# Two 1x1-convolution layers on 16 images: small sums, statistics and weight making moved to other steps, and the sums of squares moved from GpSimd to VectorE

**Trace summary.** How to read it: one execution, slowest core, us unless ns; L and a number is a source line. 1 busy time by engine, 2 the same in 40 slices (tenths; PEclk the granted TensorE clock), 3 DMA queues, 4 the chain that set the end, 5 groups by cost and what they waited for, 6 DMA issues and landing times.

```text
span 2759.8 us, 26991 instructions
## 1 busy us (share of the span) xinstructions
PE 2439.1 (88%) x10256; PEld 2011.5 (73%) x10256; DVE 1763.4 (64%) x1945; ACT 1361.1 (49%) x1419; POOL 676.2 (25%) x427
## 2 busy tenths in 40 slices
PE   2765889899989999899998999899988999989995
PEld 2554777788777887777786887778877777777784
DVE  6554557665677648676576666677576764766654
ACT  3543533566237643565435662366534654346631
POOL 0212320334002530143203331034301442033320
PEclk6887999899999999999998999999999999998998
DMA  5536575666576565765656666665557656575633
GB/s 212 194 110 231 186 245 194 233 216 237 191 251 231 181 228 170 284 216 186 232 194 240 218 239 199 212 231 210 207 194 272 225 166 232 194 278 195 218 139 115
DMA packets 172209, 579.88 MB, mean 210 GB/s; under 512 B 24112, under 2 KB 32560, under 8 KB 138800
## 3 DMA queue, kind: packets, MB, share of 16 engines
q1 hardware_dynamic: 148080, 530.96, 55.1%
q10 hardware_dynamic: 24000, 47.19, 4.8%
HBM read 506.36 MB, written 71.75 MB: 209 GB/s over the span
## 4 chain that ended last, share of the span: by engine, by line
PE 42%; DVE 22%; DMA 13%; POOL 7%; issue 7%; ACT 7%; SPq 1%; POOLq 0%; ACTq 0%; DVEq 0%
PE products L616 14%; PE products L618 13%; PE products L619 13%; POOL sqsum L882 6%; DMA r_dram<-scal 5%; DMA xs<-in_x 5%; DVE a_lo L922 4%; ACT a_hi L683 3%; DVE grp L945 3%; DVE grp L978 3%; DVE grp L964 2%; DVE ystat L984 2%; ACT sq L673 2%; DVE grp L954 2%; DVE xs L1050 1%
## 5 line engine op out<-in xcount | busy, mean ns | idle before, releaser
L616 PE MATMUL products<-a_hi,wr 128*128 128x512 f32 x3168 | 1294.9, 409 | 35.3 <-DVE grp L978 29.7
L618 PE MATMUL products<-a_hi,wr 128*128 128x512 f32 x3168 | 1275.4, 403 | 0.0
L619 PE MATMUL products<-a_lo,wr 128*128 128x512 f32 x3168 | 1272.5, 402 | 0.0
L922 DVE TENSOR_TENSOR a_lo<-grp,a_hi 128x1536 fp32r<-128x1536 f32 x288 | 511.4, 1776 | 553.4 <-ACT a_hi L683 553.3
L616 PEld LDWEIGHTS products<-a_hi,wr 128*128 128x128 f32 x3168 | 624.9, 197 | 170.3 <-issue 41.6
L683 ACT ACTIVATE a_hi<-grp 128x1536 fp32r<-128x1536 f32 x288 | 426.4, 1481 | 627.2 <-PE products L619 451.9
L619 PEld LDWEIGHTS products<-a_lo,wr 128*128 128x128 f32 x3168 | 620.3, 196 | 136.0
L618 PEld LDWEIGHTS products<-a_hi,wr 128*128 128x128 f32 x3168 | 623.0, 197 | 128.0
L882 POOL TENSOR_TENSOR sqsum<-sqsum,sq 128x512 f32<-128x512 f32 x256 | 484.4, 1892 | 184.1 <-ACT sq L673 169.0
L690 ACT ACTIVATE grp<-grp,vec 128x512 f32<-128x512 f32 x384 | 282.7, 805 | 243.0 <-DVE grp L964 243.0
L660 ACT ACTIVATE grp<-products,vec 128x512 f32<-128x512 f32 x384 | 249.4, 685 | 181.5 <-PE products L619 181.5
(11 more groups left out here) (72 smaller groups left out, 767.2 us busy)
## 6 DMA issues: line engine op xcount, KB each, us to landing
wr<-w_dram SPq DMA_DIRECT2D x249, 1152.0 KB, 6.3
grp<-in_x SPq DMA_DIRECT2D x64, 768.0 KB, 8.8
grp<-in_x SPq DMA_DIRECT2D x32, 1536.0 KB, 11.1
out<-grp ACTq DMA_DIRECT2D x60, 768.0 KB, 7.2
xs<-in_x SPq DMA_DIRECT2D x84, 512.0 KB, 4.8
xs<-in_L_conv_W SPq DMA_DIRECT2D x44, 384.0 KB, 5.6
bc<-r_dram SPq DMA_DIRECT2D x64, 256.0 KB, 5.1
w_dram<-grp SPq DMA_DIRECT2D x33, 384.0 KB, 2.8
```

Source lines behind the costliest of these rows:

```text
L616: nc.tensor.matmul(acc, hi, a_hi[:, a, c, :], start=(fresh and c == 0), stop=False, skip_group_check=True)
L618: nc.tensor.matmul(acc, lo, a_hi[:, a, c, :], start=False, stop=False, skip_group_check=True)
L619: mm = nc.tensor.matmul(acc, hi, a_lo[:, a, c, :], start=False, stop=(c == HALF - 1), skip_group_check=True)
L922: nc.vector.tensor_tensor(a_lo[:, m % OPS], operand(n, j), a_hi[:, m % OPS].bitcast(F32), ALU.subtract) \
```

**Timings so far.**

- median of 3 runs: 2756.87 us (2755.65 to 2759.37)
- profiled execution: 2761.58 us
- its span: 2759.8 us
- TensorE matmul busy: 2439.1 us, 88%
- VectorE busy: 1763.4 us, 64%
- ScalarE busy: 1361.1 us, 49%
- GpSimd busy: 676.2 us, 25%
- mean granted clock of TensorE: 0.92
- DMA: 579.88 MB, mean 210 GB/s

**Computes.**

```python
x = x + conv_block(_gn(x))   # h = gelu(LN(h W1 + b1)); h = gelu(LN(h W2 + b2)); h W3 + b3
#   LN: over the 768 channels of each point, with gamma and beta
x = x + se(_gn(x))           # x * clip((mean over points(x) W + b) / 6 + 0.5, 0, 1)
```

**Modification.**

- Every family of small sums gets counters of its own; the sums of the second normalisation (`gy`) go to the bank `turn`. In a step, they stand ahead of the second third of the matmuls, no longer ahead of the first; in jobs of role 0 and 5, the `gx` sums move from steps 1 and 2 to steps 2 and 3.
- The sums of squares are made by VectorE (`square_sum`); GpSimd makes four sums of weight blocks instead, and the first operand sum of job 0.
- The statistics of the next pair's first image are taken from its place in `grp`, not from a second load into `xs`.
- W1's preparation is interleaved with the first job. The turns of W2 are spread over jobs 0 and 1, into two banks, and the stores of the pieces have four stages.
- The loads of rstd, of means and of the squeeze weights, the output and the gates stand at other steps. The last image's means are spread by a TensorE product with a diagonal.

```diff
@@ small_at: (step, third of the step, key)
-        found += [(2, ("ln0", n - 1)), (3, ("ln1", n - 1))]
+        found += [(2, 1, ("ln0", n - 1)), (3, 1, ("ln1", n - 1))]
     if r == 5:
         if q + 1 < PAIRS:
-            found += [(1, ("gx1", 2 * q + 2)), (2, ("gx2", 2 * q + 2))]
-        found += [(2, ("yg1", 2 * q)), (3, ("yg2", 2 * q))]
+            found += [(2, 1, ("gx1", 2 * q + 2)), (3, 1, ("gx2", 2 * q + 2))]
+        found += [(2, 1, ("yg1", 2 * q)), (3, 1, ("yg2", 2 * q))]
     if r == 0:
-        found += [(1, ("gx1", 2 * q + 1)), (2, ("gx2", 2 * q + 1))]
+        first = 1 if q > 0 else 5
+        found += [(first, 1, ("gx1", 2 * q + 1)), (first + 1, 1, ("gx2", 2 * q + 1))]
...
+W2_TURN = {(0, 6, 2): (0, 1), (0, 7, 1): (2, 3), (1, 3, 2): (4, 5), (1, 4, 1): (6, 7), (1, 5, 1): (8, 9),
+           (1, 6, 2): (10, 11)}
+W2_MAKE = {(0, 7): (0, 3), (1, 1): (3, 7), (1, 4): (7, 10), (1, 5): (10, 14), (1, 6): (14, 17), (1, 7): (17, 21)}
+STAGES = 4
@@ tensor
             def ln_sum(n, tile):
-                pe.wait_ge(small_used, SMALL_NO[f"ln{tile}", n])
-                pe.wait_ge(sum_made, 2 * fasts(n) + tile + 1)
+                claim("small", ln_read, 2 * fasts(n) + tile + 1)
+                pe.wait_ge(sq_used, 4 * fasts(n) + tile + 3)
...
+            def gy_sum(im, second):
+                claim("turn", gy_read, 2 * im + 1 + second)
+                pe.wait_ge(yg_step, 2 * im + 1 + second)
+                src = gs[:, 1, 4:5] if second else gs[:, 1, 0:1]
+                nc.tensor.matmul(turn[:, 0:1], gmean[:], src, start=True, stop=True).then_inc(gy_made, 1)
@@ gpsimd
-            def add(n, no):
...
-                    op = nc.gpsimd.tensor_tensor(total, a, b, ALU.add)
-                    op.then_inc(pool_step, 1)
@@ vector
+            def square_sum(n, no):
+                tile = (0, 1, 0, 1)[no]
+                total, first = sqsum[:, tile, :], no < 2
+                dve.wait_ge(sq_ready, 4 * fasts(n) + no + 1)
+                if first:
+                    wait(dve, ln_made, 2 * fasts(n) + tile - 1)
+                terms = [(sq[:, 0, :], sq[:, 1, :]), (total, sq[:, 2, :])] if first else \
+                    [(total, sq[:, o, :]) for o in range(HALF)]
+                for s, (a, b) in enumerate(terms):
+                    wait(dve, sq_step, 10 * fasts(n) + (0, 2, 4, 7)[no] + s)
+                    op = nc.vector.tensor_tensor(total, a, b, ALU.add)
...
@@ vector, job_fast (steps 1 and 2)
                     if k == 1:
+                        if r == 0:
+                            x1(n - 1, 3)
                         t_sum(n, 2)
+                        if late:
+                            square_sum(n - 1, 2)
                         low(n, 2)
...
                     if k == 2:
                         t_sum(n, 3)
                         low(n, 3)
+                        if late:
+                            ln_var(n - 1, 0)
+                            square_sum(n - 1, 3)
```

More of the change, by code:

```diff
@@ L134, in small_at @@
+        found += [(first, 1, ("gx1", 2 * q + 1)), (first + 1, 1, ("gx2", 2 * q + 1))]
         if q > 0:
[L135 to L147, removed]
-W2_PIECES = ["W11", "W12", "W22", "S1", "S3", "S2", "S4"]
+            found += [(2, 1, ("yg1", 2 * q - 1)), (3, 1, ("yg2", 2 * q - 1))]
@@ L236, in stage, with half_at, xs_plane @@
         def stage(n):
[L238 to L246, removed]
+            place_ = m_all[:] if n % STAGES == 3 else xs[:, 2 * HC * (n % STAGES):2 * HC * (n % STAGES + 1)]
+            return place_.rearrange("p (h o) -> p h o", h=2)
+        def half_at(no):
+            return (small if no % 2 else turn)[:, 0:HC]
+        def xs_plane(t):
+            return xs[:, HW * (t % 2):HW * (t % 2 + 1)]
+        sq_flat = sq[:].rearrange("p t n -> p (t n)")
+        rows_a = [sq_flat[:, 0:C], sq_flat[:, C:2 * C], bc[:].rearrange("p a n -> p (a n)")[:, 0:C],
+                  sqsum[:].rearrange("p a n -> p (a n)")[:, 0:C], sq_flat[:, 0:C], sq_flat[:, C:2 * C]]
+        rows_b = [xs[:, HW * (r % 2):HW * (r % 2) + C] for r in range(T)]
         lw_all = rows(place(PAIRS, "Xa"))
         def lw_row(im, r):
-            if im == B - 1:
-                return lw_all[:, r, :]
             return rows_b[r] if im % 2 else rows_a[r]
@@ L267, in program @@
         m_loaded = sem("m_loaded")
-        stored = sem("stored")
+        end_stored = sem("end_stored")
+        sq_step = sem("sq_step")
+        stored = [sem(f"stored{h}") for h in range(2)]
         const_ready = sem("const_ready")
@@ L324, in wait_input @@
         def wait_input(eng, n, i):
-            if role(n) < 2:
-                eng.wait_ge(prepped, 4 * image_of(n) + i + 1)
+            if n == 0 and i > 0:
+                eng.wait_ge(prepped0, i)
+            elif role(n) < 2:
+                eng.wait_ge(prepped, max(4 * image_of(n) - 3, 0) + i + 1)
             else:
@@ L395, in store_w1 @@
                 sp.dma_start(w_dram[0, j], wr[:, j % W_SLOTS].bitcast(F32)).then_inc(w1_stored[j % W_SLOTS], 16)
[L397 to L404, removed]
-            def store_pieces(first, end):
-                for no in range(first, end):
-                    store_piece(no)
+            def store_pieces(first, end):
+                for n in range(first, end):
+                    sp.wait_ge(piece_ready, n + 1)
+                    if n < N_W2:
+                        dst = w_dram[1, ORDER.index(W2_PIECES[n % FAST]), :, :, n // FAST, :]
+                    else:
+                        tc, half = divmod(n - N_W2, 2)
+                        dst = w3_dram[2 * (tc // HALF) + half, :, :, tc % HALF, :]
+                    sp.dma_start(dst, stage(n)).then_inc(piece_stored[n % STAGES], 16)
                 return max(first, end)
@@ L468, in _ @@
[L468 to L472, removed]
+                    if n == 0 and k in (5, 6):
+                        store_w1(k)
+                    if n == 1 and k in (3, 4):
+                        spread_rstd(0, k - 3)
+                    if n == 1 and k == 6:
@@ L473, in _ @@
                         sp.wait_ge(op_ready, first_op(1) + FAST)
                         sp.dma_start(rows(W3_RAW), W3.rearrange("(p t) c -> p t c", p=P)).then_inc(raw_loaded, 16)
+                    if n == 1 and (1, k) in W2_STORE:
+                        pieces = store_pieces(pieces, W2_STORE[1, k])
                     if n == W3_JOB:
-                        pieces = store_pieces(pieces, N_W2 + sum(W3_HALVES[h] for h in range(1, k + 1)))
+                        pieces = store_pieces(pieces, N_W2 + 2 * (k - 1))
@@ new lines, in _ @@
+                    if n == W3_JOB + 1 and k == 1:
+                        pieces = store_pieces(pieces, N_W2 + N_W3)
+                    if fast(n):
+                        last = chunk_at(n, k) + 4
+                        held = n == 1 and 4 <= k < FAST
+                        for i in range(2 * FAST if n == 1 and k == FAST else last, last if held else last + 1):
+                            if i >= FAST:
+                                load_chunk(i)
+                    elif (r, k) in ((4, 1), (5, 6), (5, 7), (5, 8)) and nxt:
+                        load_chunk(32 * (q + 1) + {1: 0, 6: 1, 7: 2, 8: 3}[k])
@@ L477, in _ @@
+                    if n > 1 and fast(n - 1) and k in (3, 4):
+                        spread_rstd(n - 1, k - 3)
                     if (r, k) == (3, 2):
@@ L507, in _ @@
                         if k == 7:
-                            for row in range(3, T):
-                                load_lw(2 * q - 1, row)
-            spread_means(B - 1)
+                            load_lw(2 * q - 1, 2, 4)
+                    if r == 1 and q > 0 and k == 1:
+                        load_lw(2 * q - 1, 4, 6)
             for o in range(T):
@@ L529, in ln_sum, with claim @@
+            def claim(bank, s, value):
+                if bank in held:
+                    pe.wait_ge(*held[bank])
+                held[bank] = (s, value)
             def ln_sum(n, tile):
-                pe.wait_ge(small_used, SMALL_NO[f"ln{tile}", n])
-                pe.wait_ge(sum_made, 2 * fasts(n) + tile + 1)
+                claim("small", ln_read, 2 * fasts(n) + tile + 1)
+                pe.wait_ge(sq_used, 4 * fasts(n) + tile + 3)
                 for b in range(BLK):
-                    mm = nc.tensor.matmul(small[:, b:b + 1], sqsum[:, tile, b:TOK:BLK], ones[:, 0:1],
-                                          start=True, stop=True)
@@ L535, in ln_sum, with gx_sum @@
-                mm.then_inc(small_ready, 1)
-            def do_small(n, key):
-                what, i = key
+                    mm = nc.tensor.matmul(small[:, b:b + 1], sqsum[:, tile, b:TOK:BLK], ones[:, 0:1], start=True,
+                                          stop=True)
+                mm.then_inc(ln_made, 1)
+            def gx_sum(im, second):
+                claim("small", gx_read, 2 * im + 1 + second)
+                pe.wait_ge(xg_step, 2 * im + 1 + second)
```

(138 more changed lines are left out.)

703 lines of the change are left out of this document (367 added, 336 removed).

**Effect.** Change in run time: -7.0%.

The changed kernel takes 2566.8 us (median of 4, 2559.1 to 2570.9) against 2758.1 us: ratio 0.9303, 95% interval 0.9279 to 0.9327, faster by 191 us. The profiled execution took 2566.5 us, its span is 2564.8 us.

What follows compares the result with a forecast made beforehand. The prediction took TensorE to bound the middle of the kernel. From 2757 us it took off 95 for the middle, 70 for the start and 5 for the end: 2587 us, between 2510 and 2690.

Steps and rivals of the forecast that it cites:

- TensorE bounds the middle; idle time halves and the clock gains three points: From 1050 to 1380 us TensorE is busy 308.24 of 330 us; 11 us less idle, 9 us from the clock.
- Those gains come from the small sums' places and counters: On TensorE, small sums placed a third of a step or a whole step later bring 20 us in 330.
- The wait of 34.0 us: A TensorE wait in the kernel before, taken as a group sum standing behind the shift on VectorE.
- the sums that get another bank: Taken to be the second image's group sums; no time of their own was given.
- The adds of squares burden VectorE, so a third of the steady gain is taken off: 320 adds moved from GpSimd bring VectorE 192 us, denser in seven-step jobs, so a third of the middle's gain goes.
- the estimated 0.6: Time in us of one add of squares on VectorE, estimated from its 128x1536 subtraction of 1.78 us.
- the 243 forecast: VectorE's busy time in the 330 us: 220.10 us before, about 23 us more, 74% busy.
- The steady part gives 95 us: Gain in the middle, 300 to 2700 us, after a third is taken off for VectorE's added work.
- the 145 us worked out first: Gain over the 2400 us from 300 to 2700, from 20 us in 330, before the deduction for VectorE.
- The start gives 70 us: Spreading W2's turns over four stages and moving group sums returns 70 of 105 us of TensorE's waits.
- The end gives 5 us: At the end of the kernel, 5 us more gained.
- The way to a slower kernel, VectorE becoming the limit: In seven-step jobs the added 192 us show almost whole, only the start gains: 2827 us; chance of slower 0.07.

**Why the prediction held as a sum, and which of its steps did not.**

The prediction was 2587 us (2510 to 2690), the measurement 2566.8 us against 2758.1, 7.0% faster. Direction and size were right; the causes behind the terms were partly others. That the sum came so close is partly luck: 57 of the 191 us came from a part of the change that it doesn't mention.

The main cause of the outcome is that TensorE stands less for work that was queued badly, and so also keeps its high clock. Three parts were shown. First, the layer norm's broadcasts in SyncE's queue: moved one step later, alone, in the kernel before, they brought it from 2758.4 to 2701.3 us (2.0%). Second, the places of the small sums on TensorE: with them added, it took 2654.6 against 2750.9 us (3.5% in all); put back at the heads of their steps in the changed kernel, they cost 54 us. Third, two PSUM banks in place of one for the turned weights, with four stages in place of two for their pieces: taken back, they cost 51 us, nearly all in the first pair of images. That is 96 + 51 = 147 of the 191 us, an estimate, since the first two were measured in the kernel before and the third in the changed one.

**TensorE bounds the middle; idle time halves and the clock gains three points.** Right: idle time in 330 us fell from 22 to 11 us and the granted clock rose from 0.93 to 0.97.

**Those gains come from the small sums' places and counters.** This step failed, by what it left out. It named the sums alone; their places were worth some 40 us (1.5%) in the kernel before. More, 57 us, came from the broadcasts of the reciprocal deviation, which the prediction doesn't mention. By the time of one middle pair of images, 323.8 us before: 316.1 with the broadcasts moved, 309.5 with the sums' places as well, 305.1 in the changed kernel. SyncE issues transfers in its program's order. In the fifth job of a pair it stood 12.6 us for a deviation that GpSimd had not made yet, with the 3 MB residual load and a load for the statistics next in line. So both were late; VectorE stood 12.7 us for the second, with the residual sums behind it, TensorE stood 4.2 us for those sums, and its matmuls then started 0.43 us apart in place of 0.23. With the broadcasts one step later, VectorE's waits for such loads fell from 96.7 us to 0.4 in the whole span. The chain could have been read in the trace of before: the longest stand of VectorE on a DMA, followed back to what the issuing queue was waiting for ahead of that load.

Two readings in this step were off. The wait of 34.0 us is for the reading of a variance out of the bank, not for the shift. And the sums that get another bank are those of the second normalisation, of both images. With shared counters and one bank kept, and the sums only moved, these 34.0 us stayed; in the changed kernel they are gone. What the counters and the bank gave in time was not tried alone.

**The adds of squares burden VectorE, so a third of the steady gain is taken off.** Wrong in size and partly in kind. An add takes 0.70 us there, against the estimated 0.6, 224 us in all. Still VectorE's busy time grew by 105 us (1763.4 to 1868.8), not by 192, since its other work got shorter by some 118 us: the operand sums by 37 us (2.05 to 1.78 us each), the products for the squeeze by 35 us, and some sums of weight blocks went to GpSimd. In the 330 us looked at, it went from 220 to 246 us, close to the 243 forecast. With the adds put back on GpSimd the changed kernel took 2580.6 us, 14 us more; moved alone, in the kernel before, they cost 15 us (2766.0 against 2750.9). So the move of the adds is worth little, and its sign hangs on the rest of the kernel. The contention is visible by itself: ten additions per job on GpSimd that nobody needs, put into the changed kernel, stretched VectorE's operand sums to 2.16 us and cost 62 us. The Trainium skill, SBUF — State Buffer, section Who interferes with whom, says that a VectorE instruction with two SBUF inputs contends with a GpSimd instruction that reads SBUF, and one with at most one SBUF input doesn't, outside the modes in which VectorE uses two ports. By that rule, the sum with an operand in PSUM should not change; the trace agrees, with 1.754 us in both cases.

**The steady part gives 95 us.** The mis-sized term: six middle pairs gave 112 us (323.8 to 305.1 us each) and the last pair 9 us, 121 in all. That lies between the 145 us worked out first and the 95 us left after a third was taken off for the adds (two thirds of 145 are 97): too much was taken off. Of the 121 us, the broadcasts that it doesn't name made some 48.

**The start gives 70 us.** It gave 76 us up to the second pair, some of it of the steady kind: the broadcasts moved alone give 12 there. The reason given, turns spread over more steps, fell: with the steps of W2's work close to those of before the changed kernel took 2564.7 us. The word "stages" in that step was right, together with the second bank: one bank and two stages cost 51 us, and brought back a wait of TensorE's turns for ScalarE of 41.7 us. Which of the two counts is open. The earlier load of W2 and the statistics' places were not tried alone.

**The end gives 5 us.** It didn't: from the start of the last job to the end of the span it took 77.4 us, 75.2 before. Spreading the last image's means by TensorE did not shorten the chain.

**The way to a slower kernel, VectorE becoming the limit.** It did not come. VectorE is busy 246 of 330 us and still stands 398 us in the whole span for ScalarE's high halves.

Left open are some 44 of the 191 us, 26 of them in the six middle pairs (309.5 against 305.1 us each). The adds of squares may be 14 of them. The counters and the bank of the second normalisation, and GpSimd's sums of weight blocks, were not tried alone; for the statistics' source no difference is shown (a second load put back: 2575.9 us against 2566.8).

**What to carry to other kernels.**

Where a small write-and-read-back through DRAM shares an issuing queue with megabytes of loads, look at what the issuing engine waits for ahead of those loads, and at what stands behind it: here one step's difference in a queue was worth 2%. A small product between two steps of a busy TensorE belongs into the middle of a step, where its inputs have had time, and its result in a bank that nothing slow is being read from (for the small sums, the bank was not tried alone). Before moving elementwise work from GpSimd to VectorE, count both its own time and what it takes from VectorE's instructions with two SBUF inputs, and test it alone: moving the adds gained 14 us in one kernel and cost 15 in the other.

**What the hardware showed that was not expected.**

In the fifth job a 2 KB write took 11 us until SyncE could go on behind a 3 MB load, and 1.4 to 4.2 us with that load out of the way. The wait that mattered for the loads was another: SyncE stood 439.3 us in all for values that GpSimd had not made, with loads in line behind them, and 119.6 us when the broadcasts stood one step later; for the landing of the writes it stood 298.0 and 280.7 us. Busy GpSimd cost VectorE up to 0.38 us per 128x1536 sum of two SBUF operands (1.78 to 2.16 us) and nothing where one operand was in PSUM (1.754 us). A pause of a few microseconds was enough for the clock: after the 4.2 us at 1034 us the next matmuls ran at 1.2 GHz (granted clock 0.50), so that TensorE lost 6.6 us in those two steps of a job for 4.2 us of waiting.
